# Two blocks of a shared feed-forward layer ahead of the experts instead of one

**Trace summary.** The page is one execution under the profiler, slowest core; times in us unless marked ns, Lnnn a source line. Parts: engine busy times, 40 slices in busy tenths (PEclk is TensorE's granted clock), DMA queues, the critical chain, the costliest instruction groups (busy, mean ns, idle before and its releaser), DMA issues.

```text
span 1114.8 us, 15416 instructions
## 1 busy us (share of the span) xinstructions
PE 1075.8 (97%) x5226; PEld 878.4 (79%) x5226; DVE 483.5 (43%) x1014; ACT 398.6 (36%) x687; POOL 154.2 (14%) x193
## 2 busy tenths in 40 slices
PE   7999899899699999999999999999999999999998
PEld 5666678688488888888888888888888888888886
DVE  3103654463356646655664533331424333142434
ACT  3212344351366566656656631211212121121211
POOL 2002267370000000000000022011020201102020
PEclk9999899999899999999999999999999999999999
DMA  8662589789768688767657445023050501305041
GB/s 308 263 255 72 187 296 395 277 295 306 204 191 263 210 246 267 223 191 218 203 152 201 174 135 205 1 60 129 0 188 0 188 0 59 130 0 188 0 151 38
DMA packets 131702, 191.42 MB, mean 172 GB/s; under 512 B 9534, under 2 KB 73022, under 8 KB 129878
## 3 DMA queue, kind: packets, MB, share of 16 engines
q1 hardware_dynamic: 120118, 156.38, 43.8%
q0 software_dynamic: 11552, 34.61, 8.3%
HBM read 117.04 MB, written 73.92 MB: 171 GB/s over the span
## 4 chain that ended last, share of the span: by engine, by line
PE 86%; DVE 5%; DMA 4%; SPq 3%; ACT 1%; issue 1%; DVEq 0%; ACTq 0%
PE K L1464 10%; PE K L1465 10%; PE K L1466 10%; PE L L1466 5%; PE L L1464 5%; PE L L1465 5%; PE Rb L1466 5%; PE Rb L1464 5%; PE Rb L1465 5%; PE M L1464 4%; PE M L1466 4%; PE M L1465 4%; PE Rb L1555 3%; PE M L1493 2%; PE M L1495 2%; PE M L1494 2%
## 5 line engine op out<-in xcount | busy, mean ns | idle before, releaser
L462 ACT ACTIVATE slf<-K 128x512 f32<-128x512 f32 x64 | 38.3, 598 | 219.7 <-PE K L1466 219.0
L775 POOL DMA_INDIRECT yb<-ys_d,pos_fix x64 | 61.3, 958 | 321.4 <-DVE total L1395 253.3
L465 ACT CAST gTh<-slf 128x512 fp32r<-128x512 f32 x64 | 39.8, 621 | 183.0 <-DVE slf L475 183.0
L1464 PE MATMUL M<-w2h,gTh 128*128 128x512 f32 x256 | 99.7, 389 | 0.5 <-DVE gTl L477 0.5
L1464 PE MATMUL K<-x1h,w13h 128*128 128x512 f32 x256 | 99.7, 389 | 0.0
L1466 PE MATMUL K<-x1h,w13l 128*128 128x512 f32 x256 | 99.6, 389 | 0.0
L1465 PE MATMUL M<-w2l,gTh 128*128 128x512 f32 x256 | 99.6, 389 | 0.0
L1466 PE MATMUL M<-w2h,gTl 128*128 128x512 f32 x256 | 99.6, 389 | 0.0
L1465 PE MATMUL K<-x1l,w13h 128*128 128x512 f32 x256 | 99.6, 389 | 0.0
L475 DVE TENSOR_TENSOR slf<-L,slf 128x512 f32<-128x512 f32 x32 | 22.1, 691 | 155.9 <-PE L L1466 150.8
L1332 DVE TENSOR_TENSOR e2l<-e2raw,e2h 128x512 fp32r<-128x512 f32 x64 | 41.3, 687 | 79.3 <-ACT e2h L929 79.3
(11 more groups left out here) (248 smaller groups left out, 2469.4 us busy)
## 6 DMA issues: line engine op xcount, KB each, us to landing
w2c<-in_L_cond_w_dram SPq DMA_DIRECT2D x8, 2048.0 KB, 8.4
e1raw<-in_L_cond_W1e_dram SPq DMA_DIRECT2D x16, 1024.0 KB, 7.2
e2raw<-in_L_cond_W2e_dram SPq DMA_DIRECT2D x16, 1024.0 KB, 5.6
xr<-xs_d SPq DMA_DIRECT2D x64, 256.0 KB, 4.6
ys_d<-yo SPq DMA_DIRECT2D x32, 512.0 KB, 7.3
xtok<-in_x_dram SPq DMA_DIRECT2D x32, 256.0 KB, 7.4
x_d<-x1tok SPq DMA_DIRECT2D x8, 1024.0 KB, 8.1
xs_d<-zeros SPq DMA_DIRECT2D x8, 1024.0 KB, 8.4
```

Of the source, the lines that this page charges most:

```text
L462: nc.scalar.activation(slf[:, h % 2], U[h % 2][:], ACT.Silu).then_inc(ffn.silu, 1)
L465: nc.scalar.copy(gTh[:, h % 2], slf[:, h % 2]).then_inc(ffn.g_hi, 1)
L775: pool.indirect_dma_start(out=yb[:, c, :], out_offset=None, in_=ys_d, in_offset=bass.IndirectOffsetOnAxis(ap=pos_fix[:, c:c + 1].bitcast(U ...
L1464: mm(o, ah, bh_, start=start, stop=False)
```

**Old kernel.**

| | us |
|---|---|
| device time, median of three runs | 1113.86 |
| profiled execution, span | 1114.8 |
| TensorE matmuls busy | 1075.8 (97%) |
| VectorE busy | 483.5 (43%) |
| ScalarE busy | 398.6 (36%) |
| GpSimd busy | 154.2 (14%) |
| chain that ended last, on TensorE | 86% |

**Task.**

```python
x = x + L0(x, cond)                                  # x1: 8 blocks x 512 tokens x 512
shared = silu(x1 @ w1) * (x1 @ w3) @ w2              # w1, w3: 512 x 1024, w2: 1024 x 512
s = sigmoid(concat([x1, cond]) @ router_W)           # 8 scores per token
topk_idx = top_k(s + router_bias, 2)
gates = s_sel / (s_sel.sum() + 1e-9)
h = gelu(x1 @ W1e[e]);  y = h @ W2e[e]               # for the two experts e of the token
out = x1 + (shared + sum(gates * y)) / 3
```

**Change tried.** The shared part of block 6 (`HELD`) runs ahead of that of block 7 (`KEPT`), and both run before the experts; six blocks are left for after them (`NF`). Block 6's x1 is cut in the base stage's last block into `heldh` and `heldl`, which are the buffers of that block's input. Its shared sums go from PSUM onto its token rows `x1tok`, by 16 operations on VectorE after the scatter has read these rows, and the rows are stored to DRAM only then; its final sum needs the experts' rows alone, and is formed in the first block after the experts (`whole_sum`). The last block's experts' sums move from after step 6 to after step 5. The tensors that share memory with the held parts are loaded after the first block's up-projections.

```diff
+    NF = NB - 2
+    HELD, KEPT = NB - 2, NB - 1
...
+        heldh, heldl = xT[HELD % 3]
...
@@ SyncE
-                store_tok(t_of(b))
+                if t_of(b) != HELD:
+                    store_tok(t_of(b))
...
+            sp.wait_ge(held_lo, KC)
+            sp.wait_ge(S.v_ps, HC)
             sp.sem_inc(y_out[0], YO_FREE)
...
             load_rows(0)
+            sp.wait_ge(held_sum, TT)
+            store_held()
             sp.wait_ge(xt_f, TT)
             load_rows(1)
...
@@ GpSimd
-            gather(NB - 1, 0)
-            with pool.Fori(0, NB - 1) as b:
-                gather(b, b + 1)
+            gather(KEPT, 0)
+            gather(HELD, 1)
+            with pool.Fori(0, NF) as b:
+                gather(b, b + 2)
@@ ScalarE
+                    if b == KEPT and h < KC:
+                        act.wait_ge(xp_sb, HELD * KC + h + 1)
+                        nc.scalar.copy(heldh[:, h], xp[HELD % EARLY][:, h]).then_inc(held_hi, 1)
...
             ffn_act(act, S, 0, True, after)
+            ffn_act(act, S, 1, False)
             act.sem_inc(y_sb, Y_FREE)
+            act.wait_ge(x1_out[TOK_BUFFER[HELD]], 16)
             cut_e1(0, 0)
@@ VectorE
+                    if b == KEPT and h < KC:
+                        dve.wait_ge(held_hi, h + 1)
+                        tt(heldl[:, h], xp[HELD % EARLY][:, h], heldh[:, h].bitcast(F32), ALU.subtract).then_inc(held_lo, 1)
...
             ffn_dve(dve, S, 0, after)
+            i = TOK_BUFFER[HELD]
+            dve.wait_ge(scat[i], 16 * TT * TOPK)
+            for t in range(TT):
+                dve.wait_ge(S.sum_ps, t + 1)
+                for j in range(4):
+                    own = x1tok[i][:, t].rearrange("p (j c f) -> p j c f", j=4, c=KC)[:, j]
+                    ins = nc.vector.scalar_tensor_tensor(
+                        out=own, in0=M[t][:].rearrange("p (c j f) -> p j c f", j=4, c=KC)[:, j], scalar=1.0 / 3,
+                        in1=own, op0=ALU.mult, op1=ALU.add)
+                ins.then_inc(held_sum, 1)
+            ffn_dve(dve, S, 1)
...
-            start_sum(NB - 1, 0)
-            with dve.Fori(0, NB - 2) as b:
-                ffn_dve(dve, F, b, {2: lambda: end_sum(b)})
+            start_sum(KEPT, 0)
+            ffn_dve(dve, F, 0, {2: lambda: end_sum(0), 5: lambda: whole_sum(HELD, 1, comb)})
+            cut_block(1)
+            start_sum(0, 2)
+            with dve.Fori(1, NF - 1) as b:
+                ffn_dve(dve, F, b, {2: lambda: end_sum(b + 1)})
                 cut_block(b + 1)
-                start_sum(b, b + 1)
-            ffn_dve(dve, F, NB - 2, {2: lambda: end_sum(NB - 2), HC - 2: lambda: last_sum(NB - 2, NB - 1)})
+                start_sum(b, b + 2)
+            ffn_dve(dve, F, NF - 1, {2: lambda: end_sum(NF), HC - 3: lambda: whole_sum(NF - 1, NF + 1, acc)})
...
@@ TensorE
-            ffn(S, 0, banks_s, lambda k: pe.wait_ge(x1_lo, k + 1), lambda: None, sum_free_s,
+            ffn(S, 0, heldh, heldl, banks_s, lambda k: pe.wait_ge(held_lo, k + 1), sum_free_s,
                 w2_ready=lambda h: pe.wait_ge(wsl, UP_PIECES + 1 + h // 2))
+            ffn(S, 1, x1h, x1l, None, lambda k: pe.wait_ge(x1_lo, k + 1), lambda t: pe.wait_ge(held_sum, t + 1))
...
-            with pe.Fori(1, NB - 1) as b:
+            with pe.Fori(1, NF) as b:
                 fblock(b)
```

More of the change, by code:

```diff
@@ L301, in build @@
         x1_lo = sem("x1_lo")
+        held_hi = sem("held_hi")
+        held_lo = sem("held_lo")
+        held_sum = sem("held_sum")
         x1T_out = [sem(f"x1T_out{i}") for i in range(EARLY)]
@@ L436, in alone, with acc_before @@
             eng.sem_inc(waited[eng.engine], 1)
+        def acc_before(m):
+            return m * (2 * TT) if isinstance(m, int) and m <= 1 else m * (2 * TT) - TT
         def first(b):
@@ L538, in store_tok, with store_held @@
                 sp.dma_start(x1_view[:, b * TT:(b + 1) * TT, :], x1tok[i][:]).then_inc(x1_out[i], 16)
+            def store_held():
+                i = TOK_BUFFER[HELD]
+                sp.dma_start(x1_view[:, HELD * TT:(HELD + 1) * TT, :], x1tok[i][:]).then_inc(x1_out[i], 16)
             load_net(0)
@@ L568, in _ @@
                         load_x(b + 2, (2, 4, 5, 6).index(half))
-                if b < NB - 1:
+                if b < NF:
                     store_x1T(b)
-                store_tok(t_of(b))
+                if t_of(b) != HELD:
+                    store_tok(t_of(b))
                 if b == EARLY + 1:
@@ L595, in _ @@
             for b in range(NB):
-                tok_left(sp, b)
+                if b != HELD:
+                    tok_left(sp, b)
+            sp.wait_ge(scat[TOK_BUFFER[HELD]], 16 * TT * TOPK)
             for i in range(EARLY):
-                sp.wait_ge(x1T_out[i], 16 * ((NB - 2 - i) // EARLY + 1))
+                sp.wait_ge(x1T_out[i], 16 * ((NF - 1 - i) // EARLY + 1))
             sp.wait_ge(wsl, PIECES)
+            sp.wait_ge(held_lo, KC)
+            sp.wait_ge(S.v_ps, HC)
             sp.sem_inc(y_out[0], YO_FREE)
@@ L657, in _ @@
             alone(sp)
-            sp.dma_start(xres[:], x1_view[:, (NB - 1) * TT:NB * TT, :]).then_inc(xres_in, 16)
+            sp.dma_start(xres[:], x1_view[:, KEPT * TT:(KEPT + 1) * TT, :]).then_inc(xres_in, 16)
             sp.wait_ge(h_ps, last * KC + KC)
@@ L664, in _ @@
             store_y(last, 1)
-            sp.wait_ge(comb, TT)
-            sp.dma_start(out_view[:, (NB - 1) * TT:NB * TT, :], total[:]).then_inc(out_st, 16)
+            sp.wait_ge(acc, TT)
+            sp.wait_ge(x1_out[TOK_BUFFER[HELD]], 16)
+            sp.dma_start(xres[:], x1_view[:, HELD * TT:(HELD + 1) * TT, :]).then_inc(xres_in, 16)
+            sp.wait_ge(xf_hi, KC)
+            sp.wait_ge(xf_lo, KC)
+            sp.dma_start(x1raw[:], x1T_d[:, 1:2, :].rearrange("p b n -> p (b n)")).then_inc(x1raw_in, 16)
+            sp.wait_ge(comb, TT)
+            sp.dma_start(out_view[:, KEPT * TT:(KEPT + 1) * TT, :], total[:]).then_inc(out_st, 16)
+            sp.wait_ge(acc, acc_before(1) + TT)
+            sp.dma_start(xres[:], x1_view[:, 0:TT, :]).then_inc(xres_in, 16)
+            sp.wait_ge(comb, 2 * TT)
+            sp.dma_start(out_view[:, HELD * TT:(HELD + 1) * TT, :], total[:]).then_inc(out_st, 16)
             def fblock(b, ends):
-                sp.wait_ge(acc, b * (2 * TT) + TT)
+                sp.wait_ge(acc, acc_before(b + 1) + TT)
                 alone(sp)
@@ L678, in fblock @@
                                  ).then_inc(x1raw_in, 16)
[L679 to L682, removed]
+                sp.wait_ge(comb, (b + 2) * TT)
+                alone(sp)
+                sp.dma_start(out_view[:, ds(b * TT - TT, TT), :], total[:]).then_inc(out_st, 16)
                 for t in range(TT if ends else 0):
-                    sp.wait_ge(comb, (b + 1) * TT + t + 1)
+                    sp.wait_ge(comb, (b + 2) * TT + t + 1)
                     sp.dma_start(out_view[:, b * TT + t:b * TT + t + 1, :], total[:, t:t + 1]).then_inc(out_st, 16)
-            with sp.Fori(0, NB - 2) as b:
+            with sp.Fori(1, NF - 1) as b:
                 fblock(b, False)
-            fblock(NB - 2, True)
+            fblock(NF - 1, True)
             sp.wait_ge(out_st, 16 * (NB - 1 + TT))
@@ L933, in cut_x @@
                 if first(g):
-                    act.wait_ge(S.v_ps, HC)
+                    act.wait_ge(S.v_ps, 2 * HC)
                 else:
@@ L963, in _ @@
                 cut_e1(0, m)
-            act.wait_ge(S.g_lo, HC)
+            act.wait_ge(S.g_lo, 2 * HC)
             nc.scalar.activation(gelu_on[:], iotap[:], ACT.Gelu).then_inc(a0, 1)
@@ L1002, in _ @@
             fblock(0)
-            with act.Fori(1, NB - 1) as b:
+            with act.Fori(1, NF) as b:
                 fblock(b)
@@ L1408, in add_shared @@
                 if isinstance(of, int) and of == 0:
-                    dve.wait_ge(S.sum_ps, t + 1)
+                    dve.wait_ge(S.sum_ps, TT + t + 1)
                 else:
-                    dve.wait_ge(F.sum_ps, of * TT - TT + (t + 1))
+                    dve.wait_ge(F.sum_ps, of * TT - 2 * TT + (t + 1))
                 fused(t, M[t][:], 1.0 / 3, n, done_)
@@ L1429, in end_sum, with whole_sum @@
                     for t in range(TT):
-                        add_expert(t, k, m * (2 * TT) + (k * TT + t + 1), acc if k == 0 else comb)
-            def last_sum(b, m):
+                        add_expert(t, k, acc_before(m) + (k * TT + t + 1), acc if k == 0 else comb)
+            def whole_sum(b, m, ends):
                 prepare(b, m)
@@ L1438, in last_sum @@
                     for t in range(TT):
-                        add_expert(t, k, m * (2 * TT) + t + 1 if k > 0 else None, acc)
+                        add_expert(t, k, acc_before(m) + t + 1 if k > 0 else None, ends if k > 0 else acc)
             def cut_block(b):
@@ L1447, in _ @@
             cut_block(0)
-            start_sum(NB - 1, 0)
-            with dve.Fori(0, NB - 2) as b:
-                ffn_dve(dve, F, b, {2: lambda: end_sum(b)})
```

(27 more changed lines are left out.)

**Predicted.** TensorE was taken to bound the kernel, with time won or lost only where it stops. The sum was 1113.86 - 7.7 (stop) - 0.5 (last block) + 0.5 (new copies and cuts) = about 1106 us, range 1102.8 to 1108.6.

**Effect.** The kernel now needs 0.67% less time.

The changed kernel takes 1107.10 us, the median of four runs (1104.07 to 1107.96), against 1113.88 us before (four runs by then). The ratio is 0.9933 with a 95% interval of 0.9912 to 0.9954, so it is faster by 5.1 to 9.8 us. The profiled execution took 1107.96 us, with a span of 1105.8 us; before, the span was 1114.8 us.

What follows compares the result with a forecast made beforehand.

Steps and rivals of the forecast that it cites:

- Stop: TensorE before the experts' first matmul: the 11.06 us stop loses 7.7 us; the 5.92 us chain stays, 3.3 us left.
- Clock: Behind the experts' stop: the 3.3 us stop loses the clock too, no gain counted; otherwise up to 1.7 us more won.
- Last block: In the last block: sums move one step earlier and the 0.54 us wait should go, counted as 0.5 us won.
- First layer: Last base block: eight new copies and cuts of some 0.69 us may hold the ranking up by about 0.5 us.
- The largest fear: New copies, cuts and sixteen additions all exposed, plus 1.7 us clock drop: 11.5 against 8.2, 1117 us; slower given 0.03.
- The main term: Before the experts: a second block covers the wait for gathered token rows, 7.7 us won.

**Why the prediction was right, and what it missed.**

The main cause is the wait for the first expert group's rows. In the kernel before, TensorE stopped 11.06 us between the shared block and the experts: 5.14 us for the rest of VectorE's 6.67 us wait for the rows, whose load SyncE issues only after the fills with zeros and the group's two weight matrices, and 5.92 us for turning and cutting them. With a second shared block in between the rows are there, 2.75 us of the turning and cutting run while TensorE still finishes that block, and the stop is 3.17 us. When the changed kernel had the first group's loads held back to the second block's end, the stop was 15.19 us and the whole gain was lost (1118.31 us against 1106.79 unaltered and 1115.58 before, on one chip). With the kernel before altered only to load weights and rows ahead of the fills, the stop was 3.17 us too.

- Stop: the prediction said that the chain of turning and cutting (5.92 us) stays behind the block's last cut, that 7.7 us are won and 3.3 us of stop are left. Measured: a chain of 5.92 us again, 7.9 us won, 3.17 us left.
- Clock: the prediction priced the clock behind the shorter stop as before, neither gain nor loss. That the clock falls came true, but the term was mis-sized. The shorter stop is followed by 0.50 in 3.4 us and 0.59 in the next 3 us, 2.9 us lost instead of 1.8, so 1.1 us of the gain went back. With 13 matmuls without use in the stop the clock stayed at 1.00 and the kernel took 1102.53 us.
- Last block: half a microsecond was expected from summing one step earlier, and TensorE's 0.54 us wait there did go.
- First layer: half a microsecond was reserved for the new copies and cuts. They cost TensorE nothing: in the last block of the first layer (206.75 to 227.06 us before, 206.19 to 224.92 after) it stands still for 0.24 us in both kernels, though VectorE and ScalarE do four operations more each. The largest fear, that the new work is exposed and costs 11.5 us, did not come about; the sixteen additions took 3.26 us in all on VectorE, and TensorE waited for none of them.
- Missed: ScalarE may not begin the first shared block before earlier token rows are scattered. TensorE lost 0.45 us and, in another profile, 2.83 us to it, with a clock of 0.57 in the 4 us behind; in two other profiles of changed kernels it lost nothing. Before, ScalarE waited 0.76 us at this place and TensorE nothing. Whether the change makes this wait more likely is open.
- Missed as well: a wait for a piece of weights inside the first layer was 3.64 us before and 2.75 us after. It was shorter in all four profiles of changed kernels (2.30 to 2.75 us) than in both with the old first layer (3.64 and 4.14 us); why is open.

The sum by the traces, without the clock in the first layer, which varies from profile to profile, is -7.9 + 1.1 - 0.5 + 0.45 - 0.9 = -7.8 us of span. The measured time is longer than the span by 2.2 us in the changed kernel and by 1.7 to 1.8 in the kernel before, so about 0.4 us of that is not won in time. The medians give -6.8, within the interval. The main term was right by its mechanism; that the total came within about 1 us is partly luck, as the terms that were missed or mis-sized nearly cancel.

**What to carry to other kernels.**

When an engine stops between two stages, split the stop into the transfer it waits for and the work that is left once the transfer is there. Independent work put in between hides the whole first part; the second follows the last piece of that work, and only what fits under its end is hidden (here 2.75 of 5.92 us). Price what comes behind a stop as well: here a 3.2 us stop cost another 2.9 us of clock, and useless matmuls in it paid (1102.53 us against 1106.79). And a transfer moved forward in a queue pushes others back: loading the first weights and rows ahead of the fills took 7.9 us off one stop and opened another of 3.33 us a group later.

**What the hardware showed.**

What a stop costs in clock isn't set by its length alone. After 11.06 us the granted clock was 0.50 (1.2 of 2.4 GHz) in 3.4 us and 0.97 in the next 3, 1.8 us lost; after 3.17 us in the changed kernel it was 0.50 and 0.59, in its second profile 0.50 and 0.62, 2.9 us lost. In the old kernel with its loads moved forward a stop of 3.17 us, too, lost only 1.6 us (0.54, then 1.00). TensorE had been busy without a pause for 65 us or more before each of these stops. Shorter stops, at one place in the first layer, show the same: after 2.30 and 2.41 us the clock was 0.55 and 0.57 in the 3 us from 203 us on, after 2.44 and 2.75 us it stayed at 1.00.

The Trainium skill, "TensorE: Matmul & The Clock Gate", section "HAM oscillation — how this bites in real kernels", describes bursts of matmuls that start at half clock after a wait for data. The traces here agree with it at the experts' start: the matmuls start at 0.50 behind each of the stops of 3.17, 11.06 and 15.19 us, and at 1.00 where the stop was filled. The two first-layer waits of 2.44 and 2.75 us, with 1.00 behind them, show that not every wait for data ends so.

The first layer, the same code in the old kernel and in its copy with the rows loaded early, ended 3.7 us apart (227.06 and 223.35). A single pair of traces can't be read to better than that there.
